# Graph attention stage: attention and message products kept apart, the running sums' carry moved to TensorE, edge lines requested in the middle of a block

## The chip, the cores and the metric

One core of a Trainium2 chip runs the whole program. The metric is device time in microseconds (us) from start to end of the program; the kernel before has a median of 10,059.73 us over three runs (10,047.99 to 10,061.47). Engines are named as in the profile: PE is TensorE (matmul) and PEld its weight load, DVE is VectorE, ACT is ScalarE, POOL is GpSimd, SP is the engine that starts the plain DMAs. An "indirect request" is one instruction on POOL that starts a gather of 128 rows.

## The reference

Four graph layers run one after another on 6,250 nodes and 206,250 edges, sorted by target node. Only the last is changed:

```python
w_m = (efeat @ W_msg + b_msg).reshape(E, in_f, -1)
w_a = (efeat @ W_attn + b_attn).reshape(E, in_f, -1)
h_src = feat[src][:, :, None]
e1 = w_m * h_src
e2 = w_a * h_src
seg_max = jax.ops.segment_max(e2, dst, num_segments=N)
ex = jnp.exp(e2 - seg_max[dst])
denom = jax.ops.segment_sum(ex, dst, num_segments=N)
attn = ex / denom[dst]
ft = jax.ops.segment_sum(e1 * attn, dst, num_segments=N)
return ft.sum(axis=1)
```

So each edge has a 16 by 16 matrix of attention products `e2` and one of message products `e1`, and per target node a maximum, a sum of exponentials and a weighted sum are wanted for each of the 256 positions.

## The kernel before

Edges are laid out over 128 partitions and taken four at a time (a "quad"); all edges of a quad have one target node, unused places being filled with a large negative attention value. `QB = 4` quads make a block, so a block is 128 x 16 edges, and `NBQ = 110` blocks follow one another in a loop of two blocks per turn. `CH = 256` is one matrix, `S` holds for each quad the running maximum (columns 0:256), the sum of exponentials and the weighted sum (256:768).

What one block needs, by engine (`at` is the block, `at.plus(1)` the next):

- SP loads the lines (features, source index) of quads 0 and 1 of a block (`load`), and stores `S`: the maxima in `keep_tops`, the sums in `keep`.
- ACT copies the indices at which the lines of quads 2 and 3 are found (`line_index`, into `attn_line_at`). It does that for block k+3 as the last thing of its step for block k, and for blocks 0 to 2 ahead of the loop.
- POOL requests the 16 groups of source rows of a block (`sources`, into `attn_got`), then the two lines of quads 2 and 3 of the next block (`lines`), waits for them, and adds to their indices (`ids_of`). `lines` for block k waits, on semaphore `s_at`, for `line_index` of block k.
- PE transposes the lines (`turned`), multiplies the edge features with both weight matrices into PSUM (`matrices`, half a quad at a time: `attn_w`), and adds the four edges of a quad by four products with the identity (`quad_sum`, `attn_q`).
- DVE multiplies with the source row (`times`, both kinds into one tile `attn_T`), takes the maximum over a quad and the running maximum forward and back, subtracts it, multiplies the messages with the exponentials into `attn_X`, and adds the quad sums to the running sum (`sums`). The eight `times` of the next block are placed between these as `ahead`. The first of them waits until all 16 groups of source rows of that block have landed.
- ACT takes the exponentials and copies the transposed features (`features`).

The order on every engine is written out by hand; engines meet only at semaphores, and each engine runs its instructions in order.

Of the kernel before, what the change touches and what calls it, by code (L numbers as in the profile page):

```python
# [96 lines left out]
def gnn_kernel(nc, a, out):  # L97
# [28 lines left out]
    with ctx:  # L126
# [1921 lines left out]
        with c:  # L2048
# [8 lines left out]
            T = [sb(f"attn_T{b}", [P, QB, 4, 2 * CH], c=banks) for b in range(2)]  # L2057
# [5 lines left out]
            s_w, s_v, s_one, s_turn, s_ef, s_t, s_prod, s_quad, s_taken, s_sub, s_e, s_x, s_state = seml(  # L2063
                "w", "v", "one", "turn", "ef", "t", "prod", "quad", "taken", "sub", "e", "x", "state")
# [5 lines left out]
            halves = (slice(0, QB // 2), slice(QB // 2, QB))  # L2070
            with nc.Block() as block:
                @block.sync
                def _(e):
# [23 lines left out]
                    def keep_tops(at):  # L2097
                        turn_wait(e, s_sub, at.of(2, 1))
                        e.dma_start(state_rows[:, at.cols(QB), 0:CH], S[at.b][:, :, 0:CH]).then_inc(s_tops[at.b], 16)

                    def keep(at):
                        if at.k < NBQ - 4:
                            load_next(at.plus(2))
                        if at.k < NBQ - 1:
                            keep_tops(at.plus(1))
                        turn_wait(e, s_state, at.of(1, 1))
                        e.dma_start(state_rows[:, at.cols(QB), CH:], S[at.b][:, :, CH:]).then_inc(s_sc[at.b], 16)
# [8 lines left out]
                def _(e):  # L2116
                    def sources(at):
# [39 lines left out]
                def _(e):  # L2157
# [13 lines left out]
                    def matrices(at, q, half):  # L2171

                        if q + half == 0:
                            turn_wait(e, s_ef, at.of(1, 2))
                        turn_wait(e, s_t, at.of(2 * QB, 2 * q + half + 1))
                        for n in range(2):
                            r0 = (2 * half + n) * RW
                            e.matmul(pw[half][:, n * 512:(n + 1) * 512], efT[at.b][r0:r0 + RW, q, :], Wc[r0:r0 + RW, :],  # L2178
                                     start=True, stop=True).then_inc(s_col[n], 1)
# [9 lines left out]
                    def quad_matrices(at, q):  # L2189
                        if at.k < NBQ:  # L2190
                            for half in range(2):
                                matrices(at, q, half)

                    def quad_sums(at, half):
                        if at.k >= 0:
                            for q in range(QB // 2):
                                quad_sum(at, QB // 2 * half + q)

                    def step(at):
                        quad_matrices(at.plus(1), 0)  # L2200
                        quad_sums(at.plus(-1), 0)
                        for q in range(1, QB):
                            quad_matrices(at.plus(1), q)
                        if at.k < NBQ - 2:
                            turned(at.plus(2))
                        quad_sums(at.plus(-1), 1)

                    turned(At(0))
                    for q in range(QB):
                        for half in range(2):  # L2210
                            matrices(At(0), q, half)
                    turned(At(1))
                    walk(e, NBQ, step, head=2)
# [4 lines left out]
                def _(e):  # L2218
                    e.sem_inc(s_ef, 1)
                    e.sem_inc(s_x, 3)  # L2220
# [14 lines left out]

                    def step(at):
                        if at.k < NBQ - 2:
                            marks(at.plus(2))
                        for n, half in enumerate(halves):
                            e.wait_ge(s_sub, at.of(2, n + 1))  # L2240
                            if at.k > 0:
                                e.wait_ge(s_quad, at.of(QB, QB // 2 * (n + 1) - QB))
                            e.activation(X[:, half, :, 0:CH], T[at.b][:, half, :, 0:CH], ACT.Exp).then_inc(s_x, 1)  # L2243
                        e.wait_ge(s_e, at.of(1, 1))
                        e.activation(scale[:, :], drop[:, :], ACT.Exp).then_inc(s_x, 1)
# [12 lines left out]
                    walk(e, NBQ, step, head=2, tail=4)  # L2258

                @block.vector  # L2260
                def _(e):
# [8 lines left out]
                    e.sem_inc(s_taken, 2)  # L2270

                    def times(at, q, half):

                        n = 2 * q + half
                        if n == 0:
                            e.wait_ge(s_got[at.b], at.half(16 * E4, 16 * E4))
                            if at.k >= 2:
                                e.wait_ge(s_prod, at.of(2, -2))
                        for t in range(2):
                            e.wait_ge(s_col[t], at.of(2 * QB, n + 1))  # L2280
                        e.tensor_tensor(T[at.b][:, q, 2 * half:2 * half + 2, :].rearrange("p n (i o) -> p (n i) o", o=D),  # L2281
                                        pw[half].rearrange("p (i o) -> p i o", o=D),
                                        got[at.b][:, 2 * n:2 * n + 2, :].rearrange("p n f -> p (n f)")[:, :, None].to_broadcast(
                                            [P, 4 * D, D]),
                                        ALU.mult).then_inc(s_t, 1)

                    def sums(at, q):

                        Sb = S[at.b]
                        if q == 0 and at.k >= 2:  # L2290
                            e.wait_ge(s_sc[at.b], at.half(16, 0))
                        e.wait_ge(s_quad, at.of(QB, q + 1))
                        e.wait_ge(s_taken, at.of(QB, q + 2))
                        e.scalar_tensor_tensor(
                            out=Sb[:, q, CH:], in0=carried[:, :] if q == 0 else Sb[:, q - 1, CH:],
                            scalar=same_q[:, bass.ds(at.of(QB, q), 1)], in1=pq[q % 2][:, :],
                            op0=ALU.mult, op1=ALU.add).then_inc(s_taken, 1)

                    def a_block(at):
                        Sb, Tb, So = S[at.b], T[at.b], S[1 - at.b]  # L2300
                        prev, nxt = at.plus(-1), at.plus(1)
                        more, before = at.k < NBQ - 1, at.k > 0
# [11 lines left out]
                        def ahead(*which):  # L2314
                            for q, half in which:
                                if more:
                                    times(nxt, q, half)

                        def add(q):
                            if before:  # L2320
                                sums(prev, q)

                        e.wait_ge(s_t, at.of(2 * QB, 2 * QB + 2))
                        ch.to(e.tensor_tensor(two[:, :, :, :], Tb[:, :, 0:2, 0:CH], Tb[:, :, 2:4, 0:CH], ALU.max))
                        if at.k >= 2:
                            e.wait_ge(s_tops[at.b], at.half(16, 0))
                        ch.to(e.tensor_tensor(Sb[:, :, 0:CH], two[:, :, 0, :], two[:, :, 1, :], ALU.max))
# [257 lines left out]
```

## Time and profile before

| | |
|---|---|
| median of three runs | 10,059.73 us |
| profiled execution, span from first to last instruction | 13,003.9 us |
| attention stage in the profile, first to last block | about 9,340 to 12,893 us |
| mean granted TensorE clock, whole span | 0.763 |
| busy share in the attention stage (500 us of it): DVE, PE, POOL | 89%, 86%, 75% |

The profiled execution is the only one with a trace and its span is 29% above the median; the page gives no time for it beside the span. Shares of busy time are means: what decides in a stage is which wait ends last. A row of the timeline has its start, how long it took (for `x2` the two together), the engine, the line of the program, what it writes and reads, and in brackets how long the engine was idle before it and what ended that.

### The profile page before, as it was taken

What the parts mean: (1) busy time and instruction counts of PE and PEld (TensorE: products, weight loads), DVE (VectorE), ACT (ScalarE), POOL (GpSimd) and SP (SyncE); (2) the same over time, 40 slices, a digit from 0 to 9 for tenths busy, and PEclk for the clock granted to TensorE, in tenths of its full rate; (3) what the DMA queues carried; (4) which work ended last, traced back from release to release, by engine and by line L of the source; (5) the groups of instructions that cost most, each with busy time, mean ns of one, the idle gap of its engine ahead of it and who ended that gap; (6) DMA issues with size and microseconds to landing.
All of it is one profiled execution on the core that took longest, in us unless ns stands there. A gap on an engine that the chain in (4) does not pass through costs nothing. (4 is left out here: it accounts for less than half of the span.)

```text
span 13003.9 us, 142499 instructions
## 1 busy us (share of the span) xinstructions
PE 8950.8 (69%) x38162; PEld 4441.1 (34%) x38162; DVE 8219.9 (63%) x14849; ACT 2527.0 (19%) x4281; POOL 6780.0 (52%) x6455
## 2 busy tenths in 40 slices
PE   2776773777777771666666666666488888888885
PEld 2333431333333330333333333334233333333332
DVE  7444442555555552555555555566488988889888
ACT  7443441111011010111111111111011111111112
POOL 0554554334443435444444444444377777777775
PEclk9887885777766765777777777778688888888887
DMA  1111111111111101100010000000122222222223
GB/s 69 41 44 38 41 42 21 26 27 25 27 27 25 26 23 15 19 19 17 19 19 19 18 19 18 18 18 12 23 65 65 65 65 65 65 66 68 65 65 107
DMA packets 495922, 492.95 MB, mean 38 GB/s; under 512 B 179009, under 2 KB 394840, under 8 KB 494937
## 3 DMA queue, kind: packets, MB, share of 16 engines
q1 hardware_dynamic: 298201, 371.17, 8.7%
q0 software_dynamic: 197504, 119.78, 6.0%
q14 instruction: 189, 1.55, 0.0%
q8 instruction: 28, 0.46, 0.0%
HBM read 240.53 MB, written 249.95 MB: 38 GB/s over the span
## 5 line engine op out<-in xcount | busy, mean ns | idle before, releaser
L1688 PE MATMUL sheaf_acc<-sheaf_hot_hi,sheaf_wide 128*128 128x392 bf16 x9672 | 2145.8, 376 | 1144.1 <-issue 627.8
L1608 POOL DMA_INDIRECT sheaf_got<-tab,sheaf_idx x1612 | 1664.6, 1033 | 2091.5 <-DVEq L1969 1607.4
L2127 POOL DMA_INDIRECT attn_got<-tab,attn_line x1760 | 2393.3, 1360 | 604.2 <-issue 557.4
L2186 PE MATMUL attn_q<-attn_X,ident 128*128 128x512 f32 x3520 | 1835.0, 681 | 9.3 <-DVE attn_X L2356 8.6
L1688 PEld LDWEIGHTS sheaf_acc<-sheaf_hot_hi,sheaf_wide 128*128 128x128 bf16 x9672 | 1015.4, 113 | 2062.4 <-issue 1668.0
L1862 DVE TENSOR_SCALAR sheaf_hot_hi<-sheaf_number,src_hi 128x784 bf16<-128x784 f16 x1612 | 684.7, 425 | 1421.8 <-remote 1125.8
L2178 PE MATMUL attn_w<-src_hi 32*128 32x512 f32 x3520 | 1120.8, 826 | 524.1 <-ACT src_hi L2234 317.7
L1213 POOL DMA_INDIRECT nnconv_got<-tab,nnconv_idx x1116 | 1058.2, 948 | 370.3 <-issue 322.2
L2281 DVE TENSOR_TENSOR attn_T<-attn_w,attn_got 128x1024 f32<-128x1024 f32 x880 | 1055.4, 1220 | 247.3 <-DMA attn_got<-tab,attn_line 175.3
L2186 PEld LDWEIGHTS attn_q<-attn_X,ident 128*128 128x128 f32 x3520 | 767.7, 225 | 1019.9 <-issue 1019.9
L788 PE MATMUL gcn_acc<-gcn_hot,pieces 128*128 128x512 bf16 x3906 | 974.9, 403 | 96.1 <-issue 91.5
L705 POOL DMA_INDIRECT gcn_got<-tab,gcn_idx x868 | 848.0, 977 | 308.0 <-issue 273.2
L1381 DVE TENSOR_TENSOR nnconv_prod<-nnconv_w,nnconv_got 128x1024 f32<-128x1024 f32 x434 | 489.3, 1145 | 801.1 <-remote 580.7
L1242 PE MATMUL nnconv_w<-nnconv_W,nnconv_tT 64*128 64x256 f32 x3224 | 707.9, 561 | 345.2 <-DVE nnconv_prod L1381 178.6
L1255 PE MATMUL nnconv_acc<-nnconv_hot,pieces 128*128 128x512 bf16 x2604 | 672.1, 415 | 224.8 <-issue 123.3
L2178 PEld LDWEIGHTS attn_w<-src_hi 32*128 32x128 f32 x3520 | 340.6, 224 | 1202.6 <-issue 1202.6
L2243 ACT ACTIVATE attn_X<-attn_T 128x2048 f32<-128x2048 f32 x220 | 420.4, 1911 | 1687.6 <-DVEq L85 1086.0
L733 DVE SCALAR_TENSOR_TENSOR gcn_held<-gcn_blk,blk_of,gcn_acc 128x512 f32<-128x512 f16 x186 | 138.8, 746 | 922.7 <-remote 629.2
L1242 PEld LDWEIGHTS nnconv_w<-nnconv_W,nnconv_tT 64*128 64x128 f32 x3224 | 444.7, 273 | 686.1 <-issue 633.4
L1313 ACT ACTIVATE nnconv_tT<-nnconv_t 64x416 f32<-64x416 f32 x496 | 253.9, 512 | 2151.7 <-PE nnconv_t L1231 2106.5
L1210 POOL COPY nnconv_idx<-srci 128x18 int32 (+1 forms) x62 | 12.4, 200 | 1249.0 <-DVEq L85 1162.9
L788 PEld LDWEIGHTS gcn_acc<-gcn_hot,pieces 128*128 128x128 bf16 x3906 | 394.1, 105 | 600.2 <-issue 243.6
(444 smaller groups left out, 12592.1 us busy)
## 6 DMA issues: line engine op xcount, KB each, us to landing
states<-attn_S SPq DMA_DIRECT2D x110, 1024.0 KB, 4.2
states<-attn_S SPq DMA_DIRECT2D x110, 512.0 KB
attn_got<-tab,attn_line POOLq DMA_INDIRECT x1760
sheaf_got<-tab,sheaf_idx POOLq DMA_INDIRECT x1612
gcn_key<-src_key SPq DMA_DIRECT2D x62, 384.0 KB
gcn_blk<-src_blk SPq DMA_DIRECT2D x62, 384.0 KB
nnconv_got<-tab,nnconv_idx POOLq DMA_INDIRECT x1116
nnconv_key<-src_key SPq DMA_DIRECT2D x62, 256.0 KB
```

Of the source, the lines that this page charges most:

```text
L705: e.indirect_dma_start(out=got[at.b][:, j, :], out_offset=None, in_=tab[0], in_offset=indices(idx[at.b], j)).then_inc(s_got[at.b], 16)
L788: mm = e.matmul(pacc[q][:, :], pieces[:, part, n * NBLK:(n + 1) * NBLK, :].rearrange("p b f -> p (b f)"), hot[q][:, n, :], start=n + part ...
L1213: e.indirect_dma_start(out=got[at.b][:, j, :], out_offset=None, in_=tab[1], in_offset=indices(idx[at.b], j)).then_inc(s_got[at.b], 16)
L1242: mm = [e.matmul(to[:, t * 512 + (j - 2 * g) * 256:t * 512 + (j - 2 * g + 1) * 256], tT[at.b][t * H1:(t + 1) * H1, j * P:(j + 1) * P], W2[ ...
L1255: mm = e.matmul(pacc[:, :], pieces[:, part, n * NBLK:(n + 1) * NBLK, :].rearrange("p b f -> p (b f)"), hot[q][:, n, :], start=n + part == ...
L1608: e.indirect_dma_start(out=got[at.b][:, j, D:D + T2], out_offset=None, in_=tab[2], in_offset=indices(idx[at.b], j)).then_inc(s_got[j // JH ...
L1688: mm = e.matmul(pacc[k][:, 0:HH], wide[at.b][half][:, part, col, :], hot_hi[(at.b * J + j) % NR][:, k * HH:(k + 1) * HH], start=False, sto ...
L1862: e.tensor_scalar(hot_hi[(at.b * J + j) % NR][:, :], number[:, :], src_hi[:, bass.ds(at.of(J, j), 1)], None, ALU.is_equal).then_inc(s_hot, 1)
L2127: e.indirect_dma_start(out=got[at.b][:, 4 * q + n, :], out_offset=None, in_=tab[3], in_offset=indices(ids[:, q, n, :], D + 2)).then_inc(s_ ...
L2178: e.matmul(pw[half][:, n * 512:(n + 1) * 512], efT[at.b][r0:r0 + RW, q, :], Wc[r0:r0 + RW, :], start=True, stop=True).then_inc(s_col[n], 1)
L2186: mm = e.matmul(pq[q % 2][:, :], ident[:, :], X[:, q, n, :], start=n == 0, stop=n == 3)
L2281: e.tensor_tensor(T[at.b][:, q, 2 * half:2 * half + 2, :].rearrange("p n (i o) -> p (n i) o", o=D), pw[half].rearrange("p (i o) -> p i o", ...
```

## The change

1. `attn_T` is laid out by kind: all attention products of a quad, then all message products. `times` writes both with one instruction of five dimensions.
2. Maximum, subtraction, product with the exponentials and the scaled carry, whose operands are all in SBUF, are issued as `scalar_tensor_tensor` with a factor of 1.0 (`joined`), the last three a quad at a time and not two. The subtraction for the scale (`drop`) becomes one instruction.
3. The running sum is no longer added on DVE. ACT makes four diagonal 128 x 128 matrices a block that hold 1 or 0 (`diagonals`), PE adds one more product per quad, of that matrix and the previous running sum, and ACT copies the result from PSUM into `S` (`taken`).
4. PE's order in a step is written anew, and so are ACT's and DVE's.
5. POOL requests the lines of the next block in the middle of `sources`, after 8 of the 16 requests; it still adds to the indices after the 16th. `line_index` stays where it was, the last thing of ACT's step for three blocks earlier.

```diff
@@ POOL
                         for q in range(QB):
                             if q == NP2:
                                 turn_wait(e, s_ids, at.of(1, 1))
+                                if at.k < NBQ - 1:
+                                    lines(at.plus(1))
                             for n in range(4):
                                 e.indirect_dma_start(out=got[at.b][:, 4 * q + n, :], out_offset=None, in_=tab[3],
                                                      in_offset=indices(ids[:, q, n, :], D + 2)).then_inc(s_got[at.b], 16)
...
                     def step(at):
                         sources(at)
                         if at.k < NBQ - 1:
-                            lines(at.plus(1))
                             ids_of(at.plus(1))
@@ PE
                     def quad_sum(at, q):
-                        turn_wait(e, s_prod, at.of(2, q // 2 + 1))
+                        turn_wait(e, s_prod, at.of(QB, q + 1))
                         turn_wait(e, s_taken, at.of(QB, q + 1))
                         for n in range(4):
-                            mm = e.matmul(pq[q % 2][:, :], ident[:, :], X[:, q, n, :], start=n == 0, stop=n == 3)
-                        mm.then_inc(s_quad, 1)
+                            e.matmul(pq[q % 2][:, :], ident[:, :], X[:, q, n, :], start=n == 0, stop=False)
+                        turn_wait(e, s_diag, at.of(QB, q + 1))
+                        if q == 0:
+                            turn_wait(e, s_carried, at.of(1, 1))
+                        else:
+                            turn_wait(e, s_taken, at.of(QB, q + 2))
+                        e.matmul(pq[q % 2][:, :], diag[at.b][:, q, :], carried[:, :] if q == 0 else S[at.b][:, q - 1, CH:],
+                                 start=False, stop=True).then_inc(s_quad, 1)
                     def step(at):
-                        quad_matrices(at.plus(1), 0)
-                        quad_sums(at.plus(-1), 0)
-                        for q in range(1, QB):
-                            quad_matrices(at.plus(1), q)
-                        if at.k < NBQ - 2:
-                            turned(at.plus(2))
-                        quad_sums(at.plus(-1), 1)
+                        prev, nxt, then = at.plus(-1), at.plus(1), at.plus(2)
+                        before, more, further = at.k > 0, at.k < NBQ - 1, at.k < NBQ - 2
+                        if before:
+                            quad_sum(prev, 0)
+                            quad_sum(prev, 1)
+                        if more:
+                            matrices(nxt, 1, 0)
+                            matrices(nxt, 1, 1)
+                        if before:
+                            quad_sum(prev, 2)
+                        if more:
+                            matrices(nxt, 2, 0)
+                            matrices(nxt, 2, 1)
+                            matrices(nxt, 3, 0)
+                        if before:
+                            quad_sum(prev, 3)
+                        if more:
+                            matrices(nxt, 3, 1)
+                        if further:
+                            turned(then)
+                            matrices(then, 0, 0, 1)
@@ ACT
                     def step(at):
-                        if at.k < NBQ - 2:
-                            marks(at.plus(2))
-                        for n, half in enumerate(halves):
-                            e.wait_ge(s_sub, at.of(2, n + 1))
...
-                            e.activation(X[:, half, :, 0:CH], T[at.b][:, half, :, 0:CH], ACT.Exp).then_inc(s_x, 1)
+                        prev, before = at.plus(-1), at.k > 0
+                        if before:
+                            taken(prev, 0)
+                            taken(prev, 1)
+                        diagonals(at)
+                        if before:
+                            taken(prev, 2)
+                        if at.k < NBQ - 2:
+                            marks(at.plus(2))
+                        for q in range(2):
+                            exponentials(at, q)
+                        if before:
+                            taken(prev, 3)
+                        for q in range(2, QB):
+                            exponentials(at, q)
...
                         if at.k < NBQ - 2:
                             features(at.plus(2))
                         if at.k < NBQ - 3:
                             line_index(at.plus(3))
@@ DVE
+                    def joined(out, in0, in1, op):
+                        return e.scalar_tensor_tensor(out=out, in0=in0, scalar=1.0, in1=in1, op0=ALU.mult, op1=op)
...
-                        for q, cols in enumerate((((0, 0), (0, 1)), ((1, 0), (1, 1)), ((2, 0),), ((2, 1),))):
+                        for q in range(QB):
                             n = forward(q)
-                            ahead(*cols)
+                            ahead(q)
                             ch.wait(n)
                         n = back(2)
-                        add(0)
+                        ahead(4)
                         ch.wait(n)
                         n = back(1)
-                        ahead((3, 0))
+                        ahead(5)
                         ch.wait(n)
-                        back(0)
-                        add(1)
...
+                        ch.wait(back(0))
+                        for q in range(QB):
+                            joined(Tb[:, q, 0, :, :], Tb[:, q, 0, :, :], Sb[:, q, None, 0:CH].to_broadcast([P, 4, CH]),
+                                   ALU.subtract).then_inc(s_sub, 1)
...
+                            elif q < QB - 1:
+                                ahead(5 + q)
```

How this changes the order on POOL, in two blocks of the loop. Before (`attn_got` are the source rows, `attn_line` the lines of the next block):

```order
L2127 DMA attn_got<-tab,attn_line 128x32 x8
L588 ISA
L2127 DMA attn_got<-tab,attn_line 128x32 x8
L588 ISA
L588 REGISTER_ALU x2
L2138 DMA attn_line<-in_lines,attn_line_at 128x128 x2
L588 ISA
L2144 ISA
L2144 TENSOR_TENSOR attn_line<-attn_line,void_src 128x8
```

And now:

```order
L2129 DMA attn_got<-tab,attn_line 128x32 x8
L588 ISA x2
L588 REGISTER_ALU x2
L2140 DMA attn_line<-in_lines,attn_line_at 128x128 x2
L2129 DMA attn_got<-tab,attn_line 128x32 x8
L588 ISA
L2146 ISA
L2146 TENSOR_TENSOR attn_line<-attn_line,void_src 128x8
```

The two requests of the next block's lines, with the waits in front of them, now stand ahead of the last eight requests of source rows.

On PE, one block ahead of the loop (`attn_turn` the transposes, `attn_w` the matrices, `attn_q` the sums; two `attn_w` rows are half a quad). Before:

```order
L2167 MATMUL attn_turn<-ident,attn_line 128x128 x4
L2178 MATMUL attn_w<-src_hi 128x512 x4
L2186 MATMUL attn_q<-attn_X,ident 128x512 x8
L2178 MATMUL attn_w<-src_hi 128x512 x12
L2167 MATMUL attn_turn<-ident,attn_line 128x128 x4
L2186 MATMUL attn_q<-attn_X,ident 128x512 x8
```

And now:

```order
L2189 MATMUL attn_q<-attn_X,ident 128x512 x4
L2195 MATMUL attn_q<-attn_S,srci 128x512
L2181 MATMUL attn_w<-src_hi 128x512 x4
L2189 MATMUL attn_q<-attn_X,ident 128x512 x4
L2195 MATMUL attn_q<-attn_S,srci 128x512
L2181 MATMUL attn_w<-src_hi 128x512 x6
L2189 MATMUL attn_q<-attn_X,ident 128x512 x4
L2195 MATMUL attn_q<-attn_S,srci 128x512
L2181 MATMUL attn_w<-src_hi 128x512 x2
L2168 MATMUL attn_turn<-ident,attn_line 128x128 x4
L2181 MATMUL attn_w<-src_hi 128x512 x4
```

Where three quads' matrices stood in one piece, the third quad sum now stands behind those of quad 1 and the fourth inside those of quad 3; each sum has a fifth product.

## Rows read from the trace of the kernel before

**Rows 1.** Timings of the block's first DVE instruction, count, first and last start.

```profile
L2324 DVE TENSOR_TENSOR attn_two<-attn_T x110: 2291/2293/2317, 9355.7 to 12859.5; 128x2048 f32<-128x2048 f32 x110
```

**Rows 2.** Busy time by engine in one stretch: PE, PEld, DVE, ACT, POOL, clock.

```profile
11000.00:11500.00 500.00, 430.68 (x1066) 166.96 (x1062) 447.38 (x437) 73.67 (x91) 375.11 (x298) 0.82 0.22 65
```

**Rows 3.** Groups of the attention stage: busy us, mean ns, idle before, releaser.

```profile
L2127 POOL DMA_INDIRECT attn_got<-tab,attn_line x1760 | 2393.3, 1360 | 604.2 <-issue 557.4 <-DVE attn_T L2281 37.5 <-DMA attn_line<-quad_lines 8.7
L2138 POOL DMA_INDIRECT attn_line<-in_lines,attn_line_at x220 | 229.2, 1042 | 99.3 <-issue 66.8 <-ACT attn_line_at L2226 32.5
```

**Rows 4.** Waits on POOL, 9,400 to 12,800 us: total us, times, longest.

```profile
POOL attn_line L2144 <- DMA attn_line<-in_lines,attn_line_at: 200.4, 106, 2.2
POOL attn_got L2127 <- DVE attn_T L2281: 37.5, 38, 1.0
```

**Rows 5.** Timeline, first part of one block.

```profile
11003.29 2.29 DVE L2324 TENSOR_TENSOR attn_two<-attn_T 128x2048 f32<-128x2048 f32 x1
11003.68 2.72 POOL L2127 DMA_INDIRECT attn_got<-tab,attn_line  x1 [0.31 <-issue]
11005.61 1.23 DVE L2327 TENSOR_TENSOR attn_S<-attn_two 128x1024 f32<-128x1024 f32 x1
11006.99 0.48 DVE L2305 SCALAR_TENSOR_TENSOR attn_S<-attn_S,apart_q 128x256 f32<-128x256 f32 x1 [0.15 <-DVE attn_S L2327]
11007.96 0.94 POOL L2127 DMA_INDIRECT attn_got<-tab,attn_line  x1 [0.30 <-issue]
11009.21 0.95 POOL L2138 DMA_INDIRECT attn_line<-in_lines,attn_line_at  x1 [0.31 <-issue]
11010.62 2.36 DVE L2281 TENSOR_TENSOR attn_T<-attn_w,attn_got 128x1024 f32<-128x1024 f32 x2 [3.14 <-DMA attn_got<-tab,attn_line]
11012.89 0.47 DVE L2305 SCALAR_TENSOR_TENSOR attn_S<-attn_S,apart_q 128x256 f32<-128x256 f32 x1
11013.28 2.35 DVE L2281 TENSOR_TENSOR attn_T<-attn_w,attn_got 128x1024 f32<-128x1024 f32 x2
```

**Rows 6.** Timeline, last part of the same block.

```profile
11023.14 2.29 DVE L2343 TENSOR_TENSOR attn_T<-attn_T,attn_S 128x2048 f32<-128x2048 f32 x1
11023.69 2.56 POOL L2127 DMA_INDIRECT attn_got<-tab,attn_line  x1 [0.30 <-issue]
11030.61 1.91 ACT L2243 ACTIVATE attn_X<-attn_T 128x2048 f32<-128x2048 f32 x1 [3.09 <-PE attn_q L2186]
11032.42 0.40 ACT L2245 ACTIVATE src_lo<-src_lo 128x256 f32<-128x256 f32 x1
11032.73 0.57 ACT L2234 COPY src_hi<-attn_turn 128x512 f32<-128x512 f32 x1
11033.20 0.19 ACT L2226 COPY attn_line_at<-edges_of 128x2 int32 x1
```

**Rows 7.** Timeline, PE and its weight loads in that block.

```profile
11003.00 0.34 PEld L2186 LDWEIGHTS attn_q<-attn_X,ident 128*128 128x128 f32 x1 [0.52 <-issue]
11003.86 0.24 PEld L2186 LDWEIGHTS attn_q<-attn_X,ident 128*128 128x128 f32 x1 [0.52 <-issue]
11004.34 0.19 PEld L2186 LDWEIGHTS attn_q<-attn_X,ident 128*128 128x128 f32 x1 [0.24 <-issue]
11004.77 0.19 PEld L2186 LDWEIGHTS attn_q<-attn_X,ident 128*128 128x128 f32 x1 [0.24 <-issue]
11011.99 2.26 PE L2178 MATMUL attn_w<-src_hi 32*128 32x512 f32 x8 [2.34 <-issue]
11018.21 3.60 PE L2178 MATMUL attn_w<-src_hi 32*128 32x512 f32 x8 [0.36 <-DVE attn_T L2281]
```

**Rows 8.** Timeline after the last block, with instructions of 1,792 elements.

```profile
12921.47 2.02 DVE L2511 TENSOR_TENSOR attn_st<-attn_st,attn_inv 128x1792 f32<-128x1792 f32 x1
12923.64 2.02 DVE L2513 SCALAR_TENSOR_TENSOR attn_st<-attn_times,attn_st 128x1792 f32<-128x1792 f32 x1 [0.15 <-DVE attn_st L2511]
12924.61 1.87 POOL L2421 DMA_INDIRECT attn_st<-states,last_quad  x1 [0.30 <-issue]
```

More of the change, by code:

```diff
@@ new lines, in taken, with exponentials @@
+                    def taken(at, q):
+                        if q == 0 and at.k >= 2:
+                            e.wait_ge(s_sc[at.b], at.half(16, 0))
+                        e.wait_ge(s_quad, at.of(QB, q + 1))
+                        e.copy(S[at.b][:, q, CH:], pq[q % 2][:, :]).then_inc(s_taken, 1)
+                    def exponentials(at, q):
+                        e.wait_ge(s_sub, at.of(QB, q + 1))
+                        if at.k > 0:
+                            e.wait_ge(s_quad, at.of(QB, q + 1 - QB))
+                        e.activation(X[:, q, :, 0:CH], T[at.b][:, q, 0, :, :], ACT.Exp).then_inc(s_x, 1)
@@ L2244, in step @@
                         e.wait_ge(s_e, at.of(1, 1))
-                        e.activation(scale[:, :], drop[:, :], ACT.Exp).then_inc(s_x, 1)
+                        if before:
+                            e.wait_ge(s_carried, at.of(1, 0))
+                        e.activation(scale[:, :], drop[:, :], ACT.Exp).then_inc(s_scale, 1)
                         if at.k < NBQ - 2:
@@ L2277, in times @@
                             if at.k >= 2:
-                                e.wait_ge(s_prod, at.of(2, -2))
+                                e.wait_ge(s_prod, at.of(QB, -QB))
                         for t in range(2):
                             e.wait_ge(s_col[t], at.of(2 * QB, n + 1))
[L2281 to L2297, printed above, removed]
+                        e.tensor_tensor(T[at.b][:, q, :, 2 * half:2 * half + 2, :].rearrange("p t n (i o) -> p n t i o", o=D),
+                                        pw[half].rearrange("p (n t i o) -> p n t i o", n=2, t=2, o=D),
+                                        got[at.b][:, 2 * n:2 * n + 2, :].rearrange("p n (t i) -> p n t i", t=2)[:, :, :, :, None]
+                                        .to_broadcast([P, 2, 2, D, D]), ALU.mult).then_inc(s_t, 1)
                     def a_block(at):
                         Sb, Tb, So = S[at.b], T[at.b], S[1 - at.b]
-                        prev, nxt = at.plus(-1), at.plus(1)
-                        more, before = at.k < NBQ - 1, at.k > 0
+                        nxt, more = at.plus(1), at.k < NBQ - 1
                         def forward(q):
@@ L2312, in back, with ahead @@
                                 in1=Sb[:, q, 0:CH], op0=ALU.add, op1=ALU.max))
[L2314 to L2321, printed above, removed]
+                        def ahead(n):
+                            if more:
+                                times(nxt, n // 2, n % 2)
@@ L2345, in a_block @@
-                        ch.to(e.tensor_tensor(drop[:, :], So[:, QB - 1, 0:CH], Sb[:, 0, 0:CH], ALU.subtract))
-                        ch.do(e.tensor_scalar(drop[:, :], drop[:, :], 0.0, None, ALU.min))
-                        ch.tell(s_e)
-                        ahead((3, 1))
-                        add(2)
-                        add(3)
-                        if before:
-                            e.wait_ge(s_taken, at.of(QB, 2))
-                            e.sem_inc(s_state, 1)
-                        for n, half in enumerate(halves):
-                            e.wait_ge(s_x, at.of(3, 3 + n + 1))
-                            e.tensor_tensor(X[:, half, :, CH:], Tb[:, half, :, CH:], X[:, half, :, 0:CH],
-                                            ALU.mult).then_inc(s_prod, 1)
```

89 lines of the change are left out of this document (45 added, 44 removed).

## Prediction

> **What bounds the kernel now.** I read first the windows of the attention stage, then its groups, then what POOL and DVE wait for, and last the timeline of one block. The first instruction of a block (`attn_two`) starts 110 times between 9,355.7 and 12,859.5 us, so a block takes 3,503.8 / 109 = 32.1 us [rows 1]. In such a stretch DVE is busy 89%, PE 86%, POOL 75% of the time [rows 2]: three engines near their limit, which a mean cannot rank. POOL's rows can. It issues 16 requests of 1.36 us and 2 of 1.04 us per block, with 0.30 us between any two [rows 3, 5], then waits 1.9 us for the two lines (200.4 / 106) and hardly for anything else [rows 4]. 16 x 1.66 + 2 x 1.34 + 1.9 and about 0.9 us for the addition to the indices is 32.1 us: POOL has no slack at all. DVE on the other hand stands for 3.14 us before the first product of the next block because source rows have not landed [rows 5].
>
> A request takes 0.95 us by itself, but 2.72 and 2.56 us where DVE runs a long instruction with both operands in SBUF [rows 5, 6]: each ends 0.82 us or so behind that instruction. That is what makes the mean 1.36 us.
>
> **Rewriting as `scalar_tensor_tensor`.** One instruction of this kind with two SBUF operands and 1,792 elements takes 2.02 us, like the `tensor_tensor` of that size ahead of it, so DVE gains nothing by it. And the request beside it takes 1.87 us and ends 0.82 us behind it [rows 8], exactly as beside a `tensor_tensor`: POOL is held up by it too. The Trainium skill (SBUF — State Buffer, section Who interferes with whom) says that a DVE instruction with two SBUF inputs contends with a GpSimd instruction that reads SBUF; by that rule the trace agrees. The same section infers that `tensor_tensor` does not hold up descriptor generation; here it does, by 1.6 us a time. If the page's inference held for the new form alone, requests would take 1.25 us throughout, and the forecast below would become about 10,790 us.
>
> **DVE's work.** Gone are four running sums a block, the `min`, and some hand-overs of 0.15 us; a quad at a time adds four fixed costs. Starts are 1.14 us apart for the products (2.27 us for two), 0.39 us for `scalar_tensor_tensor` of 256 elements [rows 5], and I take 1.15 us for one of 1,024 (the row of 1.23 us less the same overlap). Per block: 8 x 1.14 + 2.3 + 1.2 + 7 x 0.39 + 0.3 + 4 x 1.15 + 0.4 + 4 x 1.15 + 0.7 = 26 us. The new layout of the product keeps its 1,024 elements and runs of 16; from 0 to 0.1 us each, I take 0. By itself this is worth 2 to 3 us a block.
>
> **The moved request is what decides.** `lines` of block k+2 waits for `line_index` of block k+2, which ACT makes as the last thing of its step k-1. In the timeline that copy stands at 11,033.20, that is 29.9 us behind the start of its block [rows 5, 6], some 2 us ahead of the next block's start. Before, POOL asked for the lines 5.9 us behind a block's start (11,009.21), so with 8 us in hand. Now it asks 8 requests earlier, 8 x 1.66 = 13.3 us: it comes too early, waits, and behind the waiting instruction stand the last eight source rows of block k+1. DVE waits for all 16 of them before its first product in block k, about 4 us behind the block's start. Two line requests and eight source requests don't fit between 2 us before and 4 us behind. DVE stops, and its delay delays the next line index: a ring closes over ACT, POOL, DVE that is gone round once per block, and its length is the new time of a block.
>
> The ring, piece by piece:
> - Line index to POOL: 0.2 us.
> - Ten requests. Free they take 10 x 1.25 - 0.3 = 12.2 us, at the mean of before 10 x 1.66 - 0.3 = 16.3 us. The first 7 us lie beside the last message products, the carry, the maxima and the first forward step, all with two SBUF inputs; after that DVE is stopped. In 7 us there fit 3 to 4 instead of 5 to 6 requests, so 2 us more than free: 14.2 us.
> - Landing of the last: 11,007.96 + 0.94 to 11,010.62 is 1.7 us [rows 5].
> - DVE from the first product to the last subtraction: 8 x 1.14 + 6 x 0.39 + 0.3 + 0.4 + 4 x 1.15 = 16.7 us.
> - ACT behind it: an exponential of 1,024 elements, between 0.40 us for 256 and 1.91 us for 2,048 by proportion 1.05 us; then scale, features and line index with 0.31, 0.47 and 0.19 us from start to start [rows 6], with hand-overs 2.2 us.
> - First wait for PE. In PE's new order the third quad sum stands behind the halves of quad 1 and ahead of quad 2. DVE by itself reaches the fifth product after 4 x 1.14 + 4 x 0.39 = 6.1 us. PE can begin the second half of quad 1 when the second product is done (2.75 us), needs 1.1 to 1.8 us for it (2.26 and 3.60 us for two halves), then ten passes of the sum (a float32 product is two rows), then the half of quad 2. The weight loads show passes 0.86 us apart after a pause and 0.43 us later [rows 7], the two levels of the clock, 1.2 and 2.4 GHz, of which the mean granted was 0.82 [rows 2]. Ten passes are 4.3 us, with four slow ones 6.0 us. In all 9.5 to 12.6 us, a wait of 3.4 to 6.5; as PE stands idle while DVE is stopped, I take 5.0 us.
> - Second wait: the fourth sum between the halves of quad 3 makes the eighth product ready 7.8 to 10.9 us behind the fifth's start, where DVE comes after 8.1 us: 0 to 2.8, I take 1.0 us.
>
> Sum: 0.2 + 14.2 + 1.7 + 16.7 + 2.2 + 5.0 + 1.0 = 41.0 us a block. The lower ends give 36.2, the upper ends 46.4 us. The difference to 32.1 us is 8.9 us, on some 107 blocks 950 us (430 to 1,530). Costs off this ring count nothing: the fifth product (4 x 0.86 us on PE at full clock) but for the part above, the diagonals and PSUM copies on ACT (ACT is busy 15% [rows 2]; four copies like that of the features, 0.57 us, and four of under 0.4 us), the removed wait of 1.9 us. If PE were wanted first, these products would cost up to 3.4 us a block.
>
> The profiled execution would go from 13,003.9 to about 13,950 us. The median is 22% below that span, and no row says in which stage. The ring is made of engine times and landings, so I add it unshortened: 10,060 + 950 = 11,010 us. Shortened in proportion it would be 10,795 us; that is inside the range.
>
> **Rivals.**
> - The ring does not close, because the line index is there in time. Then POOL needs 18 x 1.25 + 0.9 = 23.4 us to some 28 us beside DVE and drops out; a block is DVE's 26 us and the first wait for PE, 3.4 to 5 us: 30.2 us, 1.9 us less than now. That gives 9,850 us, faster. For it speaks that the wait of 1.9 us really goes; against it that 13.3 us is more than the 8 us in hand. It decides at the place where POOL asks for lines: no wait for ACT there. Chance 0.05. That gain and PE's fifth products cancel: 10,060 us, 0.02; PE slower alone without the ring, 10,200 us, 0.02.
> - The ring closes but PE stays warm and requests are free: 36 to 38 us, 10,480 to 10,690 us. For it: only 0 to 7 us of the requests meet DVE. Against: rows 7 show slow passes after each pause. Chance 0.12.
> - PE runs at the lower level throughout, since each ring has it idle twice. Ten passes are then 8.6 us, the waits 9.5 and 5.8 us, the block 50 us: 12,000 us. Against: even after a pause the fifth pass was fast [rows 7]. Chance 0.07.
> - The forecast, block of 38 to 46.4 us: 0.72, likeliest 11,010 us.
>
> What this kernel's measurement tells from no change is about 0.2%, 20 us. Faster 0.05, same 0.02, slower 0.93. The range 10,450 to 11,450 us takes in the mild case and leaves out the cold one, the faster and the unchanged ones and the top of the forecast, together somewhat under 2 in 10.
>
> **What would show it.** In the changed profile the first line request of a block waits for `attn_line_at` of ACT, about once per block; the first product of DVE waits 6 to 9 us for `attn_got`; the fifth waits 3 to 7 us for `attn_w`; blocks are 38 to 46 us apart; requests beside `scalar_tensor_tensor` of 1,024 elements take over 1.5 us. If no request waits for `attn_line_at`, the forecast is wrong at its root. If it waits but the DVE's wait for source rows is short, the order of the ring was misread. If the block length fits and the median moves by less than 700 us, the profile's own slowness was in this stage.

## The result and the profile after

The changed kernel takes 11,209.26 us (median of four runs, 11,201.89 to 11,213.11), the kernel before 10,059.15 us: a ratio of 1.1145, 95% interval 1.1129 to 1.1160. It is 1,150 us slower. The forecast was 11,010 us, with a range of 10,450 to 11,450 us.

Whole groups of the profile page after the change (busy us, mean ns | idle before them, and what ended most of it), with the block's first instruction and a window of the stage (columns as in [rows 2]):

```profile
L2331 DVE TENSOR_TENSOR attn_T<-attn_w,attn_got 128x1024 f32<-128x1024 f32 x880 | 1073.6, 1220 | 1833.8 <-DMA attn_got<-tab,attn_line 1033.5
L2129 POOL DMA_INDIRECT attn_got<-tab,attn_line x1760 | 1804.5, 1025 | 528.6 <-issue 470.7
L2140 POOL DMA_INDIRECT attn_line<-in_lines,attn_line_at x220 | 317.8, 1444 | 2007.5 <-ACT attn_line_at L2239 1973.4
...
L2320 DVE SCALAR_TENSOR_TENSOR attn_two<-attn_T x110: 2279/2281/2291, 6419.0 to 11061.9; 128x2048 f32<-128x2048 f32 x110
...
9000.00:9500.00 500.00, 369.32 (x886) 140.48 (x886) 304.33 (x316) 103.24 (x190) 226.13 (x221) 0.78 0.17 50
```

A block takes (11,061.9 - 6,419.0) / 109 = 42.6 us, where it took 32.1 [rows 1]. The 10.5 us more, 109 times, are 1,140 us: practically the whole loss lies in this loop. Against [rows 3], where ACT's line index cost POOL 32.5 us in all, POOL now waits 1,973 us for it, 18 us a block. DVE waits 1,034 us for source rows, 9.5 us a block, where the page of the kernel before has 175 us in all, 1.6 us a block:

```profile
L2281 DVE TENSOR_TENSOR attn_T<-attn_w,attn_got 128x1024 f32<-128x1024 f32 x880 | 1055.4, 1220 | 247.3 <-DMA attn_got<-tab,attn_line 175.3
```

PE, DVE and POOL, busy 86, 89 and 75% before [rows 2], are busy 74, 61 and 45%. No engine is near its limit: time is lost to a chain of waits that closes on itself, a ring.

The chain can be followed in the timeline of one block (start, length, engine; idle time before in brackets):

```profile
8987.33 1.22 DVE L2331 TENSOR_TENSOR attn_T<-attn_w,attn_got 128x1024 f32<-128x1024 f32 x1 [9.34 <-DMA attn_got<-tab,attn_line]
8988.70 3.60 PE L2181 MATMUL attn_w<-src_hi 32*128 32x512 f32 x8 [5.64 <-DVE attn_T L2331]
8990.89 1.22 DVE L2331 TENSOR_TENSOR attn_T<-attn_w,attn_got 128x1024 f32<-128x1024 f32 x1 [0.37 <-PE attn_w L2181]
8992.23 5.44 PE L2189 MATMUL attn_q<-attn_X,ident 128*128 128x512 f32 x8
8997.51 1.02 PE L2195 MATMUL attn_q<-attn_S,srci 128*128 128x512 f32 x2
8998.46 1.14 PE L2181 MATMUL attn_w<-src_hi 32*128 32x512 f32 x8
8999.73 1.22 DVE L2331 TENSOR_TENSOR attn_T<-attn_w,attn_got 128x1024 f32<-128x1024 f32 x1 [5.69 <-PE attn_w L2181]
...
9009.61 1.23 DVE L2331 TENSOR_TENSOR attn_T<-attn_w,attn_got 128x1024 f32<-128x1024 f32 x1 [1.69 <-PE attn_w L2181]
9010.75 1.22 DVE L2320 SCALAR_TENSOR_TENSOR attn_T<-attn_T,attn_S 128x1024 f32<-128x1024 f32 x1
9013.74 0.19 ACT L2239 COPY attn_line_at<-edges_of 128x2 int32 x1
9014.75 1.45 POOL L2140 DMA_INDIRECT attn_line<-in_lines,attn_line_at  x1 [18.64 <-ACT attn_line_at L2239]
9016.50 1.43 POOL L2140 DMA_INDIRECT attn_line<-in_lines,attn_line_at  x1 [0.30 <-issue]
9018.23 1.90 POOL L2129 DMA_INDIRECT attn_got<-tab,attn_line  x1 [0.30 <-issue]
9020.44 0.95 POOL L2129 DMA_INDIRECT attn_got<-tab,attn_line  x1 [0.30 <-issue]
...
9027.94 0.95 POOL L2129 DMA_INDIRECT attn_got<-tab,attn_line  x1 [0.30 <-issue]
9030.48 1.22 DVE L2331 TENSOR_TENSOR attn_T<-attn_w,attn_got 128x1024 f32<-128x1024 f32 x1 [9.28 <-DMA attn_got<-tab,attn_line]
```

From the first product at 8,987.33 DVE works and waits until the last subtraction ends at 9,011.97; ACT makes the line index by 9,013.93; POOL's first line request starts at 9,014.75, after standing 18.64 us; the tenth request ends at 9,028.89; DVE's next first product starts at 9,030.48. Before the change the same product followed a wait of 3.14 us, and the line request at 11,009.21 had stood only the usual 0.31 us [rows 5]: it did not wait for ACT. Here the round is 43.15 us, the mean is 42.6.

### The profile page after: what moved, and what is told of

Its sections match the earlier page's. It is cut to its first block and busy times, and to the rows that moved or that the text cites. A ratio compares the mean times of both kernels' runs of the same rounds, so it can differ in the third digit from the quotient of the medians.

```text
span 11209.0 us, 145242 instructions
## 1 busy us (share of the span) xinstructions
PE 8590.0 (77%) x39042; PEld 4224.4 (38%) x39042; DVE 7939.1 (71%) x14739; ACT 2939.6 (26%) x5381; POOL 6441.8 (57%) x6455
## 5 line engine op out<-in xcount | busy, mean ns | idle before, releaser
L2331 DVE TENSOR_TENSOR attn_T<-attn_w,attn_got 128x1024 f32<-128x1024 f32 x880 | 1073.6, 1220 | 1833.8 <-DMA attn_got<-tab,attn_line 1033.5
L1688 PE MATMUL sheaf_acc<-sheaf_hot_hi,sheaf_wide 128*128 128x392 bf16 x9672 | 1919.0, 348 | 342.6 <-DVE sheaf_hot_hi L1862 342.2
L2129 POOL DMA_INDIRECT attn_got<-tab,attn_line x1760 | 1804.5, 1025 | 528.6 <-issue 470.7
L2189 PE MATMUL attn_q<-attn_X,ident 128*128 128x512 f32 x3520 | 2087.7, 748 | 3.9 <-DVE attn_X L2320 3.9
L1608 POOL DMA_INDIRECT sheaf_got<-tab,sheaf_idx x1612 | 1789.4, 1110 | 513.7 <-issue 489.2
L2181 PE MATMUL attn_w<-src_hi 32*128 32x512 f32 x3520 | 1000.3, 887 | 1237.9 <-DVE attn_T L2331 757.5
L2140 POOL DMA_INDIRECT attn_line<-in_lines,attn_line_at x220 | 317.8, 1444 | 2007.5 <-ACT attn_line_at L2239 1973.4
L2262 ACT COPY attn_S<-attn_q 128x512 f32<-128x512 f32 x440 | 257.9, 586 | 2912.6 <-PE attn_q L2195 2912.5
L2269 ACT ACTIVATE attn_X<-attn_T 128x1024 f32<-128x1024 f32 x440 | 465.1, 1057 | 814.4 <-DVE attn_T L2320 814.4
L2320 DVE SCALAR_TENSOR_TENSOR attn_T<-attn_T,attn_S 128x1024 f32<-128x1024 f32 x440 | 535.5, 1217 | 3.8
L1242 PE MATMUL nnconv_w<-nnconv_W,nnconv_tT 64*128 64x256 f32 x3224 | 524.9, 471 | 8.5 <-DVE nnconv_prod L1381 5.2
```

Of the source, the lines that this page charges most:

```text
L1608: e.indirect_dma_start(out=got[at.b][:, j, D:D + T2], out_offset=None, in_=tab[2], in_offset=indices(idx[at.b], j)).then_inc(s_got[j // JH ...
L1688: mm = e.matmul(pacc[k][:, 0:HH], wide[at.b][half][:, part, col, :], hot_hi[(at.b * J + j) % NR][:, k * HH:(k + 1) * HH], start=False, sto ...
L2129: e.indirect_dma_start(out=got[at.b][:, 4 * q + n, :], out_offset=None, in_=tab[3], in_offset=indices(ids[:, q, n, :], D + 2)).then_inc(s_ ...
L2320: return e.scalar_tensor_tensor(out=out, in0=in0, scalar=1.0, in1=in1, op0=ALU.mult, op1=op)
L2331: e.tensor_tensor(T[at.b][:, q, :, 2 * half:2 * half + 2, :].rearrange("p t n (i o) -> p n t i o", o=D), pw[half].rearrange("p (n t i o) - ...
```

## Experiments

Each is the kernel before or the changed kernel with the edits named. Block lengths are (last start - first start of `attn_two`) / 109. Ratios and differences to "before" use the kernel before as it ran beside them: median 10,051.68 us for the first four runs, 10,054.10 us for the last four. Line numbers shift by one or two from kernel to kernel.

**Line request last.** The changed kernel, its request back where it was:

```diff
-                                if at.k < NBQ - 1:
-                                    lines(at.plus(1))
...
                         if at.k < NBQ - 1:
+                            lines(at.plus(1))
                             ids_of(at.plus(1))
```

> The changed kernel with the request for the next block's lines put back behind the 16 source rows; all else as changed. Theory (the ring over the line index makes the whole loss): no line request waits for attn_line_at, DVE waits under 1.5 us a block for source rows, and the block falls from 42.6 us to about 33 us: what is left is DVE's 26 us and the waits for PE, whose sum of quads 0 and 1 ends some 10 us behind the block's start, so 10,150 us (10,000 to 10,300). Rival A (the rest of the change is a gain by itself): 30.2 us a block, 9,850 us. Rival B (the extra products on PE and not the moved request make the loss): still over 38 us a block, over 10,700 us.

**Line index first.** The changed kernel, request in the middle, but on ACT:

```diff
                     def step(at):
                         prev, before = at.plus(-1), at.k > 0
+                        if at.k < NBQ - 3:
+                            line_index(at.plus(3))
...
-                        if at.k < NBQ - 3:
-                            line_index(at.plus(3))
```

> The changed kernel, request still in the middle of a block, but the line index is made as the first thing of ACT's step and not the last, about a block earlier. Theory: the ring is opened by this one line as well; no wait for attn_line_at, and since PE then binds, the time is that of the kernel with the lines last, 33 us a block, 10,150 us. Rival A: POOL binds once the ring is open; then this is faster than the lines last by the removed wait of 1.9 us a block, 200 us. Rival B: it stays above 10,700 us because something other than the line index holds the request.

Measured: 10,285.97 us with the lines last (ratio to before 1.0234, 1.0217 to 1.0251) and 10,279.82 us with the index first (1.0226, 1.0209 to 1.0243). The two edits give back 923 and 929 of the 1,150 us, so the ring over the line index is the cause of four fifths of the loss. The rest of the change is slower than before too, by 230 us. Lines last, the block's first instruction and two rows of the waits (total us, times, longest):

```profile
L2319 DVE SCALAR_TENSOR_TENSOR attn_two<-attn_T x110: 2284/2289/2293, 6416.9 to 10136.5; 128x2048 f32<-128x2048 f32 x110
...
DVE attn_T L2330 <- PE attn_w L2180: 872.4, 328, 4.2
POOL attn_line L2138 <- ACT attn_line_at L2238: 657.6, 106, 32.5
```

The block is 34.1 us, not the 33 expected, and DVE waits for PE, 7.9 us a block. One expectation was wrong: line requests do still wait for ACT, about 6 us a block. POOL is so far ahead there that it does no harm: the kernel with the index first has no such wait in the loop and is only 6 us faster. A long wait by itself proves nothing, what stands behind it does. Rival A of the first run is refuted, as is rival A of the second, since those 6 us show that POOL doesn't bind; so is rival B of both, as neither kernel is above 10,700 us.

**Request moved alone.** The kernel before with only the request in the middle of `sources` (the POOL part of the change's diff).

> The kernel before with only the request for the lines moved to the middle of a block. Theory: the same ring closes: 0.8 us from the line index to POOL, 14 to 16 us for ten requests, 1.6 us landing, and 22.8 us from the first product to the next line index, together about 40 us a block against 32.1, so 10,900 us (10,700 to 11,100). Rival (the ring closes only in the new order of PE, ACT and DVE): the move removes POOL's wait for the lines, 1.9 us a block, 9,850 us.

Measured: 11,065.32 us (ratio 1.1003, 1.0985 to 1.1021), 41.3 us a block.

```profile
L2325 DVE TENSOR_TENSOR attn_two<-attn_T x110: 2291/2293/2318, 6419.9 to 10926.0; 128x2048 f32<-128x2048 f32 x110
...
POOL attn_line L2140 <- ACT attn_line_at L2227: 1762.7, 108, 32.5
DVE attn_T L2282 <- DMA attn_got<-tab,attn_line: 1036.1, 109, 35.5
```

The same two waits appear as in the changed kernel, in a kernel that has nothing else of the change. Moving two requests costs 1,014 us by itself, and the rival, a ring that closes only in the new order, is refuted.

**Request moved, line index first, in the kernel before.** The last kernel (request in the middle of `sources`), and on ACT:

```diff
                     def step(at):
+                        if at.k < NBQ - 3:
+                            line_index(at.plus(3))
                         if at.k < NBQ - 2:
                             marks(at.plus(2))
...
-                        if at.k < NBQ - 3:
-                            line_index(at.plus(3))
```

> The kernel before with the request moved to the middle and the line index made first in ACT's step. Theory (POOL binds the kernel before, without slack): its wait of 1.9 us a block goes and nothing takes its place up to DVE's 28.8 us of work and its waits, about 30.3 us a block, 9,860 us. Rival (DVE and PE bind as closely as POOL): 31.5 us or more a block, 10,000 us or above.

Measured: 9,919.90 us, ratio 0.9865 (0.9848 to 0.9881): 1.35% faster than before, little but clear of the noise.

```profile
L2325 DVE TENSOR_TENSOR attn_two<-attn_T x110: 2291/2293/2348, 6419.8 to 9773.8; 128x2048 f32<-128x2048 f32 x110
...
8000.00:8500.00 500.00, 432.71 (x1110) 169.83 (x1109) 467.43 (x460) 76.73 (x96) 412.27 (x312) 0.83 0.23 68
```

The block is 30.8 us and DVE is busy 93%. It is 0.5 us over the 30.3 expected and under the rival's 31.5. Hence POOL did bind the kernel before, and asking for the lines in mid-block is a good idea, worth 130 us there, as long as their index is made early enough.

**The form of the instruction.** The changed kernel with `joined` as a plain `tensor_tensor`:

```diff
-                        return e.scalar_tensor_tensor(out=out, in0=in0, scalar=1.0, in1=in1, op0=ALU.mult, op1=op)
+                        return e.tensor_tensor(out, in0, in1, op)
```

> The changed kernel with every joined operation issued as tensor_tensor again, at the same place and size. Theory (the form of the instruction costs and holds up nothing): requests beside these instructions stay at 1.4 to 1.9 us, the block at 42.6 us, the time at 11,209 us within 20. Rival (scalar_tensor_tensor holds POOL up less than tensor_tensor): the first four of the ten requests in the ring get longer by 0.5 to 1 us each, the block takes 44 us or more, over 11,350 us.

Measured: 11,210.05 us against 11,209.26. The first requests of the ring in this kernel's timeline are the same as in the changed one:

```profile
9015.65 1.45 POOL L2140 DMA_INDIRECT attn_line<-in_lines,attn_line_at  x1 [17.59 <-ACT attn_line_at L2239]
9017.40 1.43 POOL L2140 DMA_INDIRECT attn_line<-in_lines,attn_line_at  x1 [0.30 <-issue]
9019.14 1.90 POOL L2129 DMA_INDIRECT attn_got<-tab,attn_line  x1 [0.30 <-issue]
```

1.45, 1.43 and 1.90 us in both, against 0.95 us for a request by itself. A DVE instruction with both operands in SBUF holds an indirect request up whichever form it has. This agrees with the rule of the Trainium skill (SBUF — State Buffer, Who interferes with whom) that a DVE instruction with two SBUF inputs contends with a GpSimd instruction that reads SBUF, and it contradicts the same section's inference that `tensor_tensor` leaves descriptor generation alone.

**Sums later, ring closed.**

```diff
@@ PE
-                        if before:
-                            quad_sum(prev, 2)
                         if more:
                             matrices(nxt, 2, 0)
                             matrices(nxt, 2, 1)
                             matrices(nxt, 3, 0)
                         if before:
-                            quad_sum(prev, 3)
+                            quad_sum(prev, 2)
                         if more:
                             matrices(nxt, 3, 1)
+                        if before:
+                            quad_sum(prev, 3)
@@ ACT
-                        if before:
-                            taken(prev, 2)
...
                         for q in range(2):
                             exponentials(at, q)
+                        if before:
+                            taken(prev, 2)
+                        exponentials(at, 2)
                         if before:
                             taken(prev, 3)
-                        for q in range(2, QB):
-                            exponentials(at, q)
+                        exponentials(at, 3)
```

> The changed kernel, ring left closed; on PE the third quad sum moved behind the matrices of quad 2 and half of quad 3, the fourth behind those of quad 3, and on ACT the third copy behind the second exponential. Theory (the waits for PE between the first product and the line index are a term of the ring): DVE's wait of 6 us for its fifth product goes, part of it comes back because the last exponential now waits for the fourth sum; the block falls from 42.6 to 39 or 40 us, 10,850 to 10,950 us, and the wait for attn_line_at stays. Rival (the ring is closed over source rows alone and PE's waits fall into it): 11,209 us.

Measured: 11,012.24 us (ratio to before 1.0951, 1.0933 to 1.0969), 40.8 us a block: 1.8 us less, and not 2.6 to 3.6. The fifth and the eighth product in this kernel, the line index behind them, and a window (columns as in [rows 2]):

```profile
8022.10 1.23 DVE L2331 TENSOR_TENSOR attn_T<-attn_w,attn_got 128x1024 f32<-128x1024 f32 x1 [0.33 <-PE attn_w L2181]
...
8033.54 1.22 DVE L2331 TENSOR_TENSOR attn_T<-attn_w,attn_got 128x1024 f32<-128x1024 f32 x1 [3.15 <-PE attn_w L2181]
...
8040.14 0.20 ACT L2239 COPY attn_line_at<-edges_of 128x2 int32 x1
...
8000.00:8500.00 500.00, 428.05 (x935) 159.19 (x936) 318.19 (x328) 102.62 (x193) 228.81 (x235) 0.75 0.18 52
```

The wait of 5.7 us at the fifth is gone (0.33 us is left), but the third sum now stands ahead of the eighth product's matrices and costs 3.15 us there, where the fourth had cost 1.69. And the line index is ready at 8,040.34, which is 4.4 us behind the last subtraction (8,034.68 + 1.22) and not 1.96 us, because the last exponential waits for the fourth sum. So PE's waits are a term of the ring, as the theory says, and the rival is refuted; the size was missed, because two parts came back and only the one at the exponential had been expected.

**Features sooner, ring open.** The kernel with the line index first, and:

```diff
-                        for q in range(2, QB):
-                            exponentials(at, q)
+                        exponentials(at, 2)
+                        if at.k < NBQ - 2:
+                            features(at.plus(2))
+                        exponentials(at, 3)
...
-                        if at.k < NBQ - 2:
-                            features(at.plus(2))
```

> The kernel with the line index first (ring open, 34.1 us a block), and on ACT the copy of the transposed features put ahead of the last exponential. Theory (with the ring open a chain over PE binds: the features are copied only behind the last exponential, so quad 0's matrices and the first quad sum start 3 us later than their inputs allow): PE stands 4.4 us less before attn_w, DVE's wait of 4 us for its third product shrinks to about 1, the block takes 31 to 32 us, 9,950 to 10,060 us. Rival (PE's own throughput binds): 34 us a block, 10,280 us.

Measured: 9,917.83 us (ratio to before 0.9864, 0.9847 to 0.9880), 30.7 us a block, better than the 9,950 to 10,060 expected. The eighth product and the copy of the features, first two rows without this edit, next two with it (last row: a window of the kernel with it, columns as in [rows 2]):

```profile
8072.83 1.22 DVE L2331 TENSOR_TENSOR attn_T<-attn_w,attn_got 128x1024 f32<-128x1024 f32 x1 [1.68 <-PE attn_w L2181]
8076.49 0.56 ACT L2247 COPY src_hi<-attn_turn 128x512 f32<-128x512 f32 x1
...
8072.43 1.22 DVE L2331 TENSOR_TENSOR attn_T<-attn_w,attn_got 128x1024 f32<-128x1024 f32 x1 [1.68 <-PE attn_w L2181]
8072.91 0.59 ACT L2247 COPY src_hi<-attn_turn 128x512 f32<-128x512 f32 x1
...
8000.00:8500.00 500.00, 434.14 (x1239) 167.03 (x1238) 418.37 (x440) 141.29 (x260) 380.34 (x311) 0.94 0.23 68
```

The copy stood 3.7 us behind the eighth product and now stands 0.5 us behind it; these 3.2 us are worth 362 us, 3.35 us a block. So with the ring open a second chain bound the kernel, over features, the matrices of quad 0 and the first quad sums to DVE's third product, and it is worth more than the remaining 230 us. The fair comparison for the rest of the change is now the kernel before with the request moved and the index first, at 9,919.90 us: the two are level. What the rest saves on DVE and what it adds elsewhere cancel here. How much of that PE's fifth products cost is not shown, as no run takes them out alone.

**Both kinds of order mended.** The kernel with the line index first, the sums later, `turned(then)` ahead of the third sum, and `features` behind the first exponential.

> The kernel with the line index first, PE's third and fourth sums later as in the run with the sums later, the transposes ahead of the third sum, and on ACT the features behind the first exponential. Theory (DVE's 26 us of work become reachable once nothing on the way waits for PE): 28.5 to 31 us a block, 9,680 to 9,950 us, with DVE over 85% busy. Rival (POOL binds as soon as the block falls under 31 us): DVE waits for attn_got again, 31 us or more, above 9,950 us.

Measured: 9,804.10 us (9,803.77 to 9,809.35), ratio to before 0.9751 (0.9734 to 0.9767): this version beats both kernels, by 2.5% and by 12.5%. Of the 2.5%, 1.35% came with the two moves alone in the kernel before; against that kernel the rest, in this order, is worth 1.2%.

```profile
L2321 DVE SCALAR_TENSOR_TENSOR attn_two<-attn_T x110: 2279/2286/2291, 6414.1 to 9660.3; 128x2048 f32<-128x2048 f32 x110
...
8000.00:8500.00 500.00, 472.97 (x1277) 186.04 (x1274) 431.94 (x454) 143.61 (x271) 364.09 (x320) 0.90 0.24 70
...
8015.43 1.23 DVE L2332 TENSOR_TENSOR attn_T<-attn_w,attn_got 128x1024 f32<-128x1024 f32 x1 [3.15 <-PE attn_w L2181]
```

The block is 29.8 us. PE is busy 95% of the window and DVE 86%; POOL, at 73%, waits for DVE and not the other way round, so the rival is refuted. PE is now the busiest; the wait of 3.15 us at the eighth product is most of what remains on DVE. Moving the second half of quad 3 ahead of the third sum would be the next step; it was not tried.

## Why the prediction was right, point by point

- **Which step decides.** "The moved request is what decides" holds. Moved alone it costs 1,014 us, taken back it returns 925, with the line index early it gains 130.
- **POOL has no slack before.** Right; once its wait of 1.9 us is gone the block falls by 1.4 us, and DVE is then busy 93%.
- **The ring's terms**, in the round shown above against the forecast: line index to POOL 0.82 us (0.2); ten requests 14.14 us (14.2); landing 1.59 us (1.7); DVE's work to the last subtraction 24.64 less waits of 0.37, 5.69 and 1.69 = 16.9 us (16.7); ACT behind it 1.96 us (2.2); first wait for PE 0.37 + 5.69 = 6.1 us (5.0); second wait 1.7 us (1.0). The sum is 43.2 against 41.0 us. What was sized too small is the first wait, by 1.1 us, the second, by 0.7, and the hand-over to POOL, by 0.6; the other terms are off by 0.2 us together, so the fit is not a matter of errors that cancel. The fifth product starts 12.4 us behind the first, near the top of the 9.5 to 12.6 us given for it, where the forecast took 11.1: the ten passes of the sum took 6.3 us (8,992.23 to 8,998.53), a little over the 6.0 us for four slow ones, and the two halves of quad 1 took 3.60 us, the upper of the two values. The 0.37 us at the third product had no term.
- **A slip in the sum.** The lower ends add up to 36.4 us and not to 36.2. It changes neither the forecast nor the range.
- **The signs.** The line request waits for ACT once a block, the fifth product waits 5.69 us and blocks are 42.6 us apart, all as written. Two were missed by little: DVE's first product waits 9.5 us a block for source rows (6 to 9), and requests beside instructions of 1,024 elements take 1.43 to 1.45 us (over 1.5).
- **The form `scalar_tensor_tensor`.** Right: 1.215 us at 1,024 elements and 1.14 us from start to start (1.15 in the sum), the same time and the same hold on POOL as `tensor_tensor`. The scaled carry stayed one instruction a block (x110), as the sum has it and unlike what point 2 of the change says.
- **The new layout of the product.** 1,220 ns a product as before; it cost nothing.
- **The profiled execution.** The sum was made against the block and added to the median unshortened. That was right: in the profiles after, spans equal the timed runs, and the first block starts at 6,419.0 us where [rows 1] has 9,355.7. The 2,945 us by which that one execution was longer lie ahead of this stage almost to the microsecond (2,937 us). A sum shortened by 22% would have said 10,795 us and been worse.
- **The faster rival** (9,850 us if the ring doesn't close) had the right mechanism and a wrong number: with the ring open the changed kernel takes 10,280 us, not 9,850, because the chain over the features was overlooked. The forecast was untouched by it, since in the closed ring PE has time for the first sums while DVE stands still. Had the ring not closed, the forecast of that case would have missed by 4%, with the wrong sign.
- **The cold rival** (PE at the lower level throughout, 12,000 us) did not occur: the clock granted was 0.78 of full speed, against 0.82 before; the lower level would be 0.5.

## What to carry to other kernels

Before moving an instruction ahead of others on an in-order engine, write down what it waits for, when that is produced within the round of the loop, and who waits for the instructions now behind it; if the answer leads back to the producer, the round of that ring is the new time of the loop, whatever the busy shares say. A producer put last in a step because it is small and "not urgent" sets that ring: here two requests moved ahead cost 10% while the copy of 0.19 us that they need was made last in its step, and gained 1.35% once it was made first. And a long wait is harmful only if something that others need soon stands behind it: about 6 us a block for the same index cost nothing where the requests stood behind all source rows of their block.

## What the runs showed of the hardware

- A `scalar_tensor_tensor` and a `tensor_tensor` with both operands in SBUF took the same time (2.28 and 2.29 us at 2,048 elements) and held indirect requests up alike, each request ending some 0.8 us behind the instruction. Beside the products, which read PSUM, requests took 0.94 to 1.18 us in the block shown.
- Two halves of a quad's matrices that become ready together took 1.14 us for eight rows at the upper clock, no more than the 1.13 us of one half's four rows in the same block. The same eight rows took 2.26 us where the second half came later [rows 7] and 3.60 us where it came later and the clock had fallen.
- TensorE's granted clock, as a mean between the levels of 1.2 and 2.4 GHz, did not follow PE's busy share. In windows of 500 us it was 0.78 in the closed ring at 74% busy and 0.90 in the last kernel at 95%, but at 86 to 87% busy it was 0.75 with the sums later, 0.82 before and 0.94 with the features sooner.
